# A two-layer graph attention kernel on eight cores: the first pair of graphs multiplied by W_heads ahead of its softmax, the second layer's score dots on VectorE, and the other graphs' attention product in three fp32r terms

### Which function is being tuned?

```python
h = relu(layernorm(x))
def gat_heads(x, adj, W, a):              # layer 1: 4 heads; layer 2: one, on 1024 features
    Wh = einsum('bnf,hfo->bhno', x, W)
    f1 = einsum('bhno,ho->bhn', Wh, a[:, :O]);  f2 = einsum('bhno,ho->bhn', Wh, a[:, O:])
    e = leaky(f1[:, :, :, None] + f2[:, :, None, :])
    attn = softmax(where(adj > 0, e, -1e9))
    return einsum('bhnm,bhmo->bhno', attn, Wh)
h1  = concat_heads(elu(gat_heads(h, adj, W_heads, a_heads)))     # (B, 128, 1024)
out = elu(gat_heads(h1, adj, W_out, a_out))                      # (B, 128, 256)
y   = relu(out @ w1 + b1) @ w2 + b2 + out
result = x + layernorm(y) * gamma + beta
```

### Which lines change?

- `Q`: for graphs 0 and 1, h is multiplied by W_heads of two heads in one product of 512 columns, in full fp32. Their W steps then multiply this by the transposed probabilities in full fp32 (`attend_first`), and G, its splits and the three-term W are gone for this pair.
- `G` of graphs 2 to 7 is formed in three fp32r terms, from a split of h (Hh, Hl) and of the transposed probabilities (PTe, PTl).
- W_heads comes transposed from memory for heads 0 and 1 alone; those of heads 2 and 3 are turned on TensorE (wT). x's later units and W_out load in another order.
- WoT and Wo2 are gone. VectorE multiplies each graph's projection by the two halves of a_out and sums along the row (`scores2`, Nd), and W_out has 256 columns instead of 258.
- The engines' orders are new; VectorE takes eight of the 16 Wn and four of the five On (the negative part of the elu; On3 and On4 are of one graph each), two of the five layernorm outputs (LNr) and three copies of G (Gh) from ScalarE; six PTl and 16 Nd of two dots each are new on it, and 12 low parts of G are left of 16. GpSimd does all of the normalisations Sp. `WARM` goes from 36 products to 15.

```diff
-BY_PE = 4
-WARM = (21, 1, 9, 3, 1, 1)
+BY_PE = 2
+WARM = (12, 2, 1)
...
 PE_ORDER = """
-    warm0@0 hT0@0 wa0@1 warm1@0 F0@2 warm2@0 S0@3 hT1@4 warm3@0 F1@5 warm4@0 hT2@6 S1@7 F2@0 WoT0@1 WoT1@2 WoT2@3
-    WoT3@4 PT0@5 S2@6 S3@7 Wo2_0@1 G0@0 G1@2 hT3@3 PT1@4 hT4@5 F3@6 G2@7 F4@1 G3@3 S4@4 S5@5 PT2@6 S6@1 S7@0 PT3@2
-    W0@6 W1@7 W2@4 G4@3 G5@5 PT4@1 G6@2 G7@0 W3@6 G8@7 Na0@3 Na1@1 W4@5 PT5@2 G9@4 W5@0 W6@6 Nb0 Nb1 W7@5 R0@2 PT6@0
-    G10@3 G11@1 G12@6 PT7@0 Na2@7 Na3@2 Nb2 Nb3 W8@5 W9@4 R1@0 P2_0@3 G13@1 W10@6 W11@7 O0@2 P2_1@5 G14@0 G15@4
-    Na4@3 Na5@1 W12@6 W13@7 Nb4 Nb5 W14@0 W15@5 Na6@4 oT0@2 R2@6 Na7@7 Mb0@3 Ma0@1 O1@0 Nb6 P2_2@2 Y0@5 R3@6 O2@3
-    oT1@1 Nb7 Mb1@0 P2_3@2 R4@4 Ma1@5 oT2@6 O3@1 Y1@7 Mb2@3 P2_4@0 Ma2@2 O4@4 oT3@5 Y2@6 Mb3@1 Ma3@7 oT4@3 Y3@0
-    Mb4@2 Ma4@5 warm5@0 Y4@4
+    warm0@0 hT0@0 wT2@1 warm1@2 wT3@2 wa0@3 wa1 wa2 wa3 Q0@4 F0@5 Q1@6 hT1@7 S0@0 hT2@1 F1@2 Q2@3 F2@4 S1@5 Q3@7
+    S2@6 PT0@0 hT3@1 hT4@2 S3@3 PT1@4 F3@5 F4@0 W0@7 W1@1 W2@6 S4@2 PT2@3 W3@4 PT3@5 S5@0 S6@7 G4@2 G5@1 Na0@3 Na1@5
+    PT4@0 S7@7 G6@6 G7@2 G8@4 Nb0 Nb1 W4@1 PT5@7 W5@0 G9@6 G10@2 PT6@4 G11@3 PT7@5 R0@7 W6@1 W7@6 W8@0 W9@4 W10@2
+    W11@7 Na2@3 Nb2 Na3@5 Na4@1 Na5@6 G12@0 G13@4 G14@2 G15@7 P2_0@3 Nb3 O0@0 Nb4 R1@4 Nb5 oT0@2 W12@3 R2@7 P2_1@5
+    W13@4 W14@0 W15@1 P2_2@2 Mb0@6 O1@5 Ma0@7 O2@3 Na6@4 Y0@2 Na7@6 oT1@0 oT2@1 Nb6 Nb7 R3@7 Mb1@5 Ma1@3 R4@2 Ma2@0
+    Y1@1 P2_3@4 P2_4@7 Mb2@6 O3@5 O4@3 Y2@2 oT3@0 oT4@4 warm2@1 Ma3@7 Mb3@1 Mb4@6 Ma4@5 Y3@3 Y4@2
...
+        wh1 = ot[:].rearrange("p b f -> p (b f)").rearrange("p (t h o) -> p t h o", t=GP, h=H)
+        wout_f = elu_out[:].rearrange("p h (o c) -> p (h o) c", o=OB)
...
-            return pt[:, t % 2, :], bank_of[f"PT{t}"][:]
-
-        def turned_wout_parts(i):
-            o, half = divmod(i, 2)
-            return wout_t[:, o, half * 2 * PN:(half + 1) * 2 * PN], bank_of[f"WoT{i}"][:]
+            return pt_f[:, t, :] if t < GP else pt_h[:, t % 2, :], bank_of[f"PT{t}"][:]
+
+        def turned_wheads_parts(h):
+            return flat(wheads_t[:, h * OB:(h + 1) * OB, :]), bank_of[f"wT{h}"][:]
+
+        def projected_parts(n):
+            t, half = divmod(n, 2)
+            return flat(wh1[:, t, half * 2:half * 2 + 2, :]), bank_of[f"Q{n}"][:]
...
-            for h in range(H):
+            for h in range(BY_PE, H):
+                load_wheads(h)
+            load_x(1)
+            for h in range(BY_PE):
                 load_wheads_t(h)
             sp.dma_start(adj_i, adj).then_inc(adj_loaded, 16)
-            load_x(1)
+            for h in range(BY_PE):
+                load_wheads(h)
             load_x(2)
-            load_wheads(0)
-            load_wheads(1)
-            load_x(3)
-            load_wheads(2)
-            load_wheads(3)
-            with nc.allow_non_contiguous_dma("a few score weights for each partition"):
-                for c in range(2):
-                    sp.dma_start(ao_cols[:, :, c], a_out[c].rearrange("(o p) -> p o", p=P)).then_inc(ao_loaded, 16)
             for half in range(2):
-                sp.dma_start(wo_f[:, half * KH // 2:(half + 1) * KH // 2, 0:O2],
+                sp.dma_start(wout_f[:, half * KH // 2:(half + 1) * KH // 2, :],
                              W_out.rearrange("(k p) o -> p k o", p=P)[:, half * KH // 2:(half + 1) * KH // 2, :]
                              ).then_inc(wout_loaded[half], 16)
-            for n in range(4, NU1):
+            for n in range(3, NU1):
                 load_x(n)
+            sp.dma_start(ao_all[:], a_out.unsqueeze(0).to_broadcast([P, 2, O2])).then_inc(ao_loaded, 16)
...
+            def turn_wheads(h):
+                pe.wait_ge(wheads_loaded[h], 16)
+                if h == BY_PE:
+                    pe.wait_ge(patterns, 3)
+                psum = free_bank(f"wT{h}")
+                for o in range(OB):
+                    for k in range(KF):
+                        at = (o * KF + k) * P
+                        mm = pe.transpose(psum[:, at:at + P], wheads_f[:, h * KF + k, o * P:(o + 1) * P], ident[:])
+                mm.then_inc(wt_mm, 1)
+
+            def wheads_a(n):
+                h = HEADS_A[n]
+                if n == 0:
+                    pe.wait_ge(a_loaded, 16)
+                if h < BY_PE:
                     pe.wait_ge(wt_loaded[h], 16)
-                    for k in range(KF):
-                        mm = whole(psum[:, k, h:h + H + 1:H], [(wheads_t[:, h * OB + o, k * P:(k + 1) * P], a_cols[:, h, o, :])
-                                                               for o in range(OB)])
-                mm.then_inc(wa_mm, 1)
-
-            def turn_wout(i):
-
-                o, half = divmod(i, 2)
-                pe.wait_ge(wout_loaded[half], 16)
-                psum = free_bank(f"WoT{i}")
-                for j in range(KH // 2):
-                    mm = pe.transpose(psum[:, j * P:(j + 1) * P], wo_f[:, half * KH // 2 + j, o * P:(o + 1) * P], ident[:])
-                mm.then_inc(wot_mm, 1)
-
-            def wout_a(_):
-                pe.wait_ge(ao_loaded, 32)
-                for i in range(2 * KO):
-                    wait_step(pe, wot_copied, f"WoTe{i}")
-                psum = free_bank("Wo2_0")
-                for k in range(KH):
-                    mm = whole(psum[:, 2 * k:2 * k + 2], [(wout_t[:, o, k * P:(k + 1) * P], ao_cols[:, o, :]) for o in range(KO)])
-                mm.then_inc(wo2_mm, 1)
+                else:
+                    wait_step(pe, wt_copied, f"wTe{h}")
+                psum = (free_bank("wa0") if n == 0 else bank_of["wa0"])[:, 0:KF * 2 * H].rearrange("p (k c) -> p k c", k=KF)
+                for k in range(KF):
+                    mm = whole(psum[:, k, h:h + H + 1:H], [(wheads_t[:, h * OB + o, k * P:(k + 1) * P], a_cols[:, h, o, :])
+                                                           for o in range(OB)])
+                if n == H - 1:
+                    mm.then_inc(wa_mm, 1)
+
+            def project_first(n):
+
+                t, half = divmod(n, 2)
+                wait_step(pe, ht_copied, f"hTe{unit_of(UNITS1, t)}")
+                for h in (2 * half, 2 * half + 1):
+                    pe.wait_ge(wheads_loaded[h], 16)
+                psum = free_bank(f"Q{n}")[:].rearrange("p (h o) -> p h o", h=2)
+                whole(psum, [(ht[:, t, k, :], wheads_f.rearrange("p (h k) o -> p h k o", k=KF)[:, 2 * half:2 * half + 2, k, :])
+                             for k in range(KF)]).then_inc(q_mm, 1)
...
-                wait_step(pe, pt_copied, f"PTe{t}")
-                pe.matmul(free_bank(f"G{n}")[:], h_f[:, t, k * P:(k + 1) * P], pt[:, t % 2, :], start=True, stop=True).then_inc(g_mm, 1)
+                pe.wait_ge(pt_low, t + 1 - GP)
+                wait_step(pe, h_low, f"Hl{unit_of(UNITS1, t)}")
+                cols = slice(k * P, (k + 1) * P)
+                three(free_bank(f"G{n}")[:], [(h_h[:, t - GP, cols], h_l[:, t - GP, cols], pt_h[:, t % 2, :], pt_l[:, t % 2, :])]
+                      ).then_inc(g_mm, 1)
+
+            def attend_first(head):
+
+                psum = free_bank(f"W{head}")
+                for t in range(GP):
+                    wait_step(pe, pt_copied, f"PTe{t}")
+                    wait_step(pe, q_copied, f"Qe{2 * t + head // 2}")
+                    for o in range(OB):
+                        mm = pe.matmul(psum[:, o * PN + t * P:o * PN + (t + 1) * P], wh1[:, t, head, o * P:(o + 1) * P],
+                                       pt_f[:, t, head * P:(head + 1) * P], start=True, stop=True)
+                mm.then_inc(w_mm, 1)
 
             def project(n):
                 p, head = divmod(n, H)
-                pe.wait_ge(g_low, GP * KF * (p + 1))
                 if p == 0:
+                    attend_first(head)
+                    return
+                pe.wait_ge(g_low, GP * KF * p)
+                if p == 1:
...
-                    f2 = in_turn(wh2, UNITS2[u])[:, b, O2 + 1:O2 + 2]
-                    mm = pe.matmul(psum[:, b * P:(b + 1) * P], f2.to_broadcast([P, P]), ident[:], start=False, stop=(b == count - 1),
+                    pe.wait_ge(n_dots, 2 * (first + b) + 2)
+                    mm = pe.matmul(psum[:, b * P:(b + 1) * P], f12[:, first + b, 1:2].to_broadcast([P, P]), ident[:], start=False, stop=(b == count - 1),
...
+            def ln_out(n):
+                dve.wait_ge(ln_bias, n + 1)
+                first, count = UNITS1[n]
+                for b in range(first, first + count):
+                    dve.tensor_scalar(h_f[:, b, :], x_in[:, b, :], rstd1[:, b:b + 1], nbias1[:, b:b + 1], ALU.mult, ALU.add
+                                      ).then_inc(ln_scaled, 1)
+                ln_scaled_so_far.append(count)
+                dve.wait_ge(ln_scaled, sum(ln_scaled_so_far))
+                dve.tensor_scalar(graphs(h_f, UNITS1[n]), graphs(h_f, UNITS1[n]), 0.0, None, ALU.max).then_inc(ln_relu["dve"], 1)
...
+            def probs_low(t):
+                wait_step(dve, pt_copied, f"PTe{t}")
+                place, value = probs_parts(t)
```

(139 more changed lines are left out.)

114 lines of the change are left out of this document (58 added, 56 removed).

### What did one profiled run look like?

How to read it: one execution, slowest core, us unless ns; L and a number is a source line. 1 busy time by engine, 2 the same in 40 slices (tenths; PEclk the granted TensorE clock), 3 DMA queues, 4 the chain that set the end, 5 groups by cost and what they waited for, 6 DMA issues and landing times.

```text
span 131.3 us, 2264 instructions; the slowest of 8 cores (129.8 to 131.3 us)
## 1 busy us (share of the span) xinstructions
PE 121.6 (93%) x781; PEld 100.7 (77%) x781; DVE 80.8 (62%) x185; ACT 78.0 (59%) x207; POOL 55.6 (42%) x58
## 2 busy tenths in 40 slices
PE   6999999999999999999999999999999999999500
PEld 2378369995879947989959999699999989888200
DVE  5104946634997699634289137694926577777770
ACT  3110768948379999969695179917385347344500
POOL 3100863165479734361625003340325035937760
PEclk9999599995999999999999999999999999999965
DMA  2989999100000000000000000000000000020205
GB/s 62 239 206 320 305 258 179 17 0 2 2 5 0 0 0 0 0 5 0 0 0 0 5 0 2 0 0 5 0 0 0 0 0 0 10 80 0 80 17 143
DMA packets 7531, 6.38 MB, mean 49 GB/s; under 512 B 1376, under 2 KB 7520, under 8 KB 7520
## 3 DMA queue, kind: packets, MB, share of 16 engines
q1 hardware_dynamic: 7520, 6.24, 18.2%
HBM read 5.19 MB, written 1.05 MB: 48 GB/s over the span
## 4 chain that ended last, share of the span: by engine, by line
PE 91%; DVE 3%; POOL 1%; ACT 1%; issue 1%; ACTq 0%
PE bank L420 18%; PE bank L494 11%; PE bank L585 9%; PE bank L519 6%; PE bank L520 6%; PE bank L521 6%; PE bank L412 6%; PE bank L414 6%; PE bank L413 6%; PE bank L488 3%; PE bank L550 3%; PE bank L480 2%; PE bank L460 2%; PE bank L534 1%; PE bank L477 1%; PE bank L475 1%
## 5 line engine op out<-in xcount | busy, mean ns | idle before, releaser
L972 POOL TENSOR_TENSOR h_l<-elu_out,h_h 128x512 fp32r<-128x512 f32 x12 | 15.3, 1282 | 31.4 <-ACT h_h L710 21.9
L519 PE MATMUL bank<-wout_h,h_h 128*128 128x258 f32 x64 | 19.4, 303 | 0.0
L412 PE MATMUL bank<-g_h,wheads_h 128*128 128x256 f32 x64 | 19.3, 302 | 0.0
L520 PE MATMUL bank<-wout_l,h_h 128*128 128x258 f32 x64 | 18.1, 283 | 0.0
L521 PE MATMUL bank<-wout_h,h_l 128*128 128x258 f32 x64 | 18.1, 282 | 0.0
L414 PE MATMUL bank<-g_h,wheads_l 128*128 128x256 f32 x64 | 18.0, 281 | 0.0
L413 PE MATMUL bank<-g_l,wheads_h 128*128 128x256 f32 x64 | 18.0, 281 | 0.0
L803 DVE SCALAR_TENSOR_TENSOR elu_out<-elu_exp,bank 128x512 f32<-128x512 f32 x16 | 10.7, 682 | 11.2 <-ACT elu_exp L647 9.4
L494 PE MATMUL bank<-pt,h_f 128*128 128x512 f32 x32 | 16.3, 625 | 0.0
L643 ACT ACTIVATE elu_exp<-bank 128x512 f32<-128x512 f32 x16 | 9.5, 601 | 10.1 <-PE bank L414 10.1
L938 POOL TENSOR_TENSOR rstd<-ve,half_power 128x2 f32<-128x2 f32 (+1 forms) x10 | 6.6, 659 | 19.7 <-DVE ve L732 19.7
(11 more groups left out here) (106 smaller groups left out, 275.6 us busy)
## 6 DMA issues: line engine op xcount, KB each, us to landing
z<-in_W_heads_T_dram SPq DMA_DIRECT2D x4, 256.0 KB, 5.0
z<-in_L_gnn_W_heads_dram SPq DMA_DIRECT2D x4, 256.0 KB, 7.3
wo_f<-in_L_gnn_W_out_dram SPq DMA_DIRECT2D x2, 512.0 KB, 7.7
x_in<-in_x_dram SPq DMA_DIRECT2D x3, 256.0 KB, 7.2
out_dram<-z SPq DMA_DIRECT2D x3, 256.0 KB, 2.7
w_f<-in_L_gnn_w_dram SPq DMA_DIRECT2D x2, 256.0 KB, 6.7
x_in<-in_x_dram SPq DMA_DIRECT2D x2, 128.0 KB, 4.0
out_dram<-z SPq DMA_DIRECT2D x2, 128.0 KB, 3.1
```

The lines of the kernel that those rows point to most:

```text
L412: pe.matmul(psum, lh, rh, start=(k == 0), stop=False)
L519: pe.matmul(psum, h1_h[:, p % 2, head, o, cols], wo_h[:, k, :], start=(k == 0), stop=False)
L520: pe.matmul(psum, h1_h[:, p % 2, head, o, cols], wo_l[:, k, :], start=False, stop=False)
L972: pool.tensor_tensor(place, value, high_part.bitcast(F32), ALU.subtract).then_inc(done["pool"], 1)
```

### How long did it take before?

| | before |
|---|---|
| median of 3 runs (lowest, highest) | 133.11 us (132.5, 133.47) |
| the profiled execution's own time | 133.04 us |
| its span on the slowest core, 5 (all cores) | 131.3 us (129.8 to 131.3) |
| PE busy, instructions | 121.6 us (93%), 781 |
| DVE busy, instructions | 80.8 us (62%), 185 |
| ACT busy, instructions | 78.0 us (59%), 207 |
| POOL busy, instructions | 55.6 us (42%), 58 |
| share of PE in the chain that ended last | 91% |

### Did it help?

The edit saved 5.6% of the run time.

The kernel after takes 125.55 us (median of 4 runs, 125.3 to 126.88), the kernel before beside it 133.29 us. The ratio is 0.944, with a 95% interval of 0.9352 to 0.9527: faster, by 7.7 us. The profiled execution took 125.56 us; its spans are 120.9 to 123.7 us, the slowest core is core 0. In some executions further down one half of the chip is over 1% slower than the other at a lower granted clock; they count in the medians and not in the ratios.

The account below looks back on a forecast made before the run. The prediction took TensorE to bound the kernel: 133.1 us, less 9.5 us off TensorE's list, plus 3 us of waits for VectorE, tail unchanged, gave 126.6 us; it predicted 126.5 us, range 122.5 to 131.

Parts of the forecast that it names:

- count TensorE's steps: TensorE, 93% busy, bounds the kernel: 16.5 us of its steps removed, 11.3 us added, so its work falls by 5 us.
- the sum had 2.0 us: G of graphs 2 to 7: 12 G fall from 0.86 us to three products of about 0.23 us, saving 2.0 us.
- the place of the idle products: Between first scores and dense part: 3.6 us of idle products give way to Q, TensorE's list shrinking 9 to 10 us.
- 3 us of waits for VectorE in the middle: With VectorE near 100 us busy, TensorE waits for it here and there; 3 us put on these waits.
- near 100: VectorE takes over work and ends near 100 us of busy time in a span of about 123.
- 14 us were counted: VectorE's score dots: 32 row dots of 256 columns, estimated at 0.45 us each, 14 us.
- the worry: VectorE's dots and low parts make TensorE wait about 11 us, time 135 us; slower by over 1% given 0.06.
- the tail was left as it was: After TensorE's last product: the tail stays as before, with no change in time.
- 9.5 us off the list: TensorE's list, idle products included, shrinks by 9 to 10 us, entered in the sum as 9.5 us.
- 16.5 - 11.3 + 3.6: TensorE's list: 16.5 us of steps removed, 11.3 us added, 3.6 us of idle products replaced by Q.

### Why the prediction came out right, and where it was wrong

The forecast was 126.5 us, from 122.5 to 131 us; the kernel took 125.55 us, 0.944 of before.

**The main cause: TensorE has less on its list, and the largest piece tried alone is the score weights of layer 2.** The kernel before kept TensorE busy from its first scores to its end, so what is taken off its list there shortens this stretch. With the score dots moved to VectorE alone, and everything else as before, the kernel took 128.81 us against 134.31 us, 0.9605 of before; the whole change reaches 0.944. That part removes 5.3 us of TensorE's steps, the transposes of W_out and 32 instructions of two columns; with it alone about 4.7 us of the stretch go, as some 2 us of waits that these steps had covered come out. The step "count TensorE's steps" was right in kind: from the first scores to TensorE's end the whole change makes the kernel 12.1 us shorter in the slowest core. With the attention product G put back in full fp32, alone, the kernel took 127.52 us and 1.6 to 1.9 us of the stretch were lost again, for which the sum had 2.0 us.

**A gain that the sum left out: the clock behind narrow products.** In the kernel before, W_out times a_out is 32 instructions of two columns. Right after them, from 29 to 33 us, the granted clock is 0.62, half for three of these four, and the first attention products took 2.84 us instead of the 1.96 us of a core whose clock stayed whole. Two of the eight cores escaped this and were some 1.4 us quicker from the first scores to the end. With 32 such instructions put back into the kernel after, its ratio to the kernel before went from 0.944 to 0.9822, and the stretch grew by 5.0 us for 3.5 us of instructions. With wide idle products of 3.6 us in their place the ratio was 0.9643, the stretch grew by 2.4 to 3.2 us, and the clock stayed at 1.00. So W_out times a_out cost 3.5 us and, in six of eight cores, another 1.4 to 1.8 us. The traces show two levels, 1.00 and 0.50. By the Trainium skill (TensorE: Matmul & The Clock Gate, "What's actually happening") these are 2.4 and 1.2 GHz, and "activity releases the throttle"; the trace agrees on the two levels.

**The step that failed: Q doesn't fill the place of the idle products for nothing.** The prediction let the first pair's products with W_heads (Q) take over 3.6 us of idle products at 13 to 17 us. In the kernel before, these nine idle products took the low clock themselves (0.40 us each, where an idle product takes 0.22 us at the full clock), so it slowed no work. In the kernel after, the first Q waits 1.1 us for W_heads of heads 0 and 1 (core 0), starts at 13.04 us, and runs at half clock behind the narrow products of W_heads times a_heads: two Q and the score rows between them take 6.4 us instead of the 3.9 us of their full rate (1.72, 0.44 and 1.72 us). The first scores come 3.2 us later than before, and 2.5 us of this is the clock. That the clock does this was seen in one execution: with eight idle products set among the narrow ones, the clock stayed whole in five cores and the first scores came at 17.0 to 18.5 us, in the three others it fell for 6.8 or 10.2 us and they came at 20.6 to 22.4 us. In a core where it stayed whole the two Q and the score rows took 3.9 us. That kernel took 128.07 us, as the slowest core sets the time.

**The second step that failed: 3 us of waits for VectorE in the middle.** They aren't there: TensorE waits 0.7 us for VectorE between the first scores and the end, for a layernorm output. VectorE is 92.8 us busy, not near 100. The busy time was too high by a plain miscount: a core has eight graphs and so 16 dots, not 32 (the list of changes names 16 steps Nd where the order has eight). They take 7.4 us (0.42 us and 0.08 us for the accumulator each) where 14 us were counted. By the Trainium skill (VectorE: DVE Perf Modes, "The TRN2 errata") an fp32 `tensor_tensor` add of N columns takes (N+151)/0.96 ns. Taken over to a dot of 256 columns, this gives an estimate of 424 ns; the trace's 421 ns agrees. But the worry was no empty one: with 3.4 us of idle passes more on VectorE between 33 and 60 us the kernel took 127.82 us, and 2.2 to 2.4 us of it reached TensorE. VectorE had about 1 us to spare there.

**A small one: the tail was left as it was.** The prediction put nothing on it. From TensorE's end to the end of the span it is 9.2 us instead of 7.9 us in the slowest core, and over all cores 8.2 to 9.3 us instead of 7.1 to 8.0 us. In the order after, the last two units' final products stand side by side, so both of their layernorms are still to be done when TensorE ends; in the order before, only the last one's was. This is read from the traces and wasn't tried.

The forecast came out near because errors cancel, and that part of it is luck: 9.5 us off the list was in truth 12.1 us, 0.7 us of waits included, and in place of 3 us of waits in the middle came 3.2 us of a late start and 1.3 us of tail. The terms that the sum prices add up to 8.8 us (16.5 - 11.3 + 3.6); the rest of its 9.5 us stands for idle products that it gives no price. Some of these are there: two rows of them between 17.6 and 19.2 us of the kernel before, 1.0 us with their gaps, which the kernel after lacks. What stays open is how the rest of the gain, beyond the dots and the 1.6 to 1.9 us of the three-term G, divides between the first pair's products and the new orders; they were not run apart.

### What carries over to other kernels?

When one engine is full from its first real work to its end, count its steps, and price a shift of work by what it takes off that engine, as long as the engine that receives it has room; test the room by adding a few cheap passes, since VectorE's busy share of 75% over the span hid 98% from 40 to 60 us. Price TensorE's products of one or two columns at more than their length: look at the granted clock of the microseconds behind them, and do such small dots on another engine if it has room. Setting them where no wide products follow is another way, which wasn't tried. A gain in five of eight cores is no gain in a time that the slowest core sets, so read the start of the dense part and its clock for every core, not for the one on the page.

### What did the runs show of the hardware that was not expected?

- 32 fp32 instructions of two columns in a row, 3.5 us, keep TensorE busy by the records (0.11 us from one to the next), and yet the granted clock falls to 0.50 behind them: in six of eight cores of the kernel before, and in all eight when they were put back into the kernel after. The eight score-row instructions then took 3.42 us instead of 1.89 us; 16 wide bf16 products of zeros for the same time left it at 1.00 in all eight.
- Low stretches before 45 us were 3.4, 6.8 or 10.2 us long in every profiled core that had one, and cores of one execution differ. Where only the one ahead of the first scores differs, as in the kernel after, cores with 3.4 us span 120.9 to 122.6 us and cores with 6.8 us 122.4 to 123.7 us. By the Trainium skill (TensorE: Matmul & The Clock Gate, "What's actually happening") the monitor's window runs free and isn't set back when a kernel starts. That cores with the same program differ here agrees with this, but no run separates it from other differences between cores.
- The path from first scores to TensorE's end repeats to 0.05 us across six cores of the kernel after (94.76 to 94.81 us), so the differences between cores of this kernel arise almost wholly ahead of it and in the tail.
